# Edge features of a graph network: columns of 33 rows in two 64-row halves of the PE array, in place of three columns stacked on 99 rows

## The edit

Before, one matmul took three columns at once: their 33-row attributes were stacked on 99 rows, and the moving operand `we3` was a block-diagonal 99x384 matrix with We three times. After, each column has a matmul of its own, 33 rows by 128 moving columns against `we2`. The columns 0 to 3 and 8 of a group lie on partitions 0 to 32, the columns 4 to 7 on partitions 64 to 96, and `tile_position` sends each to the half of the array with those rows. Columns 0 to 3 go to bank 5, 4 to 7 to bank 6, 8 to bank 7 (before: three columns in each bank). The matmuls are issued in the order 0, 4, 1, 5, 2, 6, 3, 7, 8. TensorE waits once for all banks of a group and signals once after its last matmul; before it did both per bank. The attributes of a group are loaded as 97 rows by 5x128 f32, before as 99 rows by 3x128.

```diff
+def halves_of(n):
+    order = sorted(range(n), key=lambda j: (j // (2 * CB4), j % CB4, j // CB4))
+    halves = [[j for j in range(n) if (j // CB4) % 2 == h] for h in range(2)]
+    return [(j, (j // CB4) % 2, halves[(j // CB4) % 2].index(j)) for j in order]
+
+PAIRED = 1 + max(at for _, _, at in halves_of(EC))
...
 (sync engine)
-                sp.dma_start(attr[:, slot, 0:-(-n // ET), :], ins["in_attr3"][:, ds(ET * e, -(-n // ET)), :]).then_inc(
+                m = 1 + max(at for _, _, at in halves_of(n))
+                sp.dma_start(attr[:, slot, 0:m, :], ins["in_attr2"][:, ds(PAIRED * e, m), :]).then_inc(
                     s_attr[slot], 16)
...
 (scalar engine)
-                for q in range(-(-n // ET)):
-                    m = min(ET, n - ET * q)
+                for q in range(-(-n // CB4)):
+                    m = min(CB4, n - CB4 * q)
                     act.wait_ge(s_prime, 1)
-                    act.wait_ge(s_ef_mm, ET * e + (3 * ET + q + 1))
-                    A.activation(esum[:, slot, ET * q:ET * q + m, :].rearrange("p j f -> p (j f)"),
+                    act.wait_ge(s_ef_mm, EB * e + (3 * EB + q + 1))
+                    A.activation(esum[:, slot, CB4 * q:CB4 * q + m, :].rearrange("p j f -> p (j f)"),
                                  bank(5 + q)[:, 0:m * D], ACT.Relu).then_inc(s_ef, 1)
...
 (tensor engine)
-                for q in range(-(-n // ET)):
-                    pe.wait_ge(s_prime, 1)
-                    pe.wait_ge(s_ef, ET * e + (q + 1))
-                    T_.matmul(bank(5 + q)[:, 0:ET * D], attr[:, slot, q, :], we3, start=True, stop=True).then_inc(
-                        s_ef_mm, 1)
+                banks = -(-n // CB4)
+                pe.wait_ge(s_prime, 1)
+                pe.wait_ge(s_ef, EB * e + banks)
+                for j, half, at in halves_of(n):
+                    mm = T_.matmul(bank(5 + j // CB4)[:, j % CB4 * D:j % CB4 * D + D],
+                                   attr[HALF * half:HALF * half + AE, slot, at, :], we2[HALF * half:HALF * half + AE, :],
+                                   start=True, stop=True, skip_group_check=True, tile_position=(HALF * half, 0))
+                mm.then_inc(s_ef_mm, banks)
```

More of the change, by code:

```diff
@@ L69 @@
 EC = 9
-ET = 3
+CB4 = 4
+EB = 3
+HALF = 64
 EG = -(-(-(-E // P)) // EC)
-NT = -(-(-(-E // P)) // ET)
 EL = -(-E // P) - EC * (EG - 1)
+NT = EB * (EG - 1) + -(-EL // CB4)
 ETURNS = [NB // 3, (EG - 2 - 3 * (NB // 3)) // 3]
@@ L277, in gnn_kernel @@
         rows_flat = rows_g[:].rearrange("p r q f -> p (r q f)")
-        attr = rows_flat[0:ET * AE, 0:3 * ET * P].rearrange("p (s q e) -> p s q e", s=3, q=ET)
-        we3 = rows_flat[0:ET * AE, 3 * ET * P:4 * ET * P]
+        attr = rows_flat[0:HALF + AE, 0:3 * PAIRED * P].rearrange("p (s q e) -> p s q e", s=3, q=PAIRED)
+        we2 = rows_flat[0:HALF + AE, 3 * PAIRED * P:3 * PAIRED * P + D]
         esum = run[:].rearrange("p r q f -> p (r q f)")[:, 0:3 * EC * D].rearrange("p (s j f) -> p s j f", s=3, j=EC)
@@ L324, in gnn_kernel @@
         s_same = sem("s_same")
-        s_we3 = sem("s_we3")
+        s_we2 = sem("s_we2")
         s_attr = [sem(f"s_attr{i}") for i in range(3)]
@@ L533, in _ @@
             sp.wait_ge(s_store1, 16 * NB + 16)
-            sp.dma_start(we3, ins["in_We3"]).then_inc(s_we3, 16)
+            sp.dma_start(we2, ins["in_We2"]).then_inc(s_we2, 16)
             def edge_rows(e, slot, use, n):
                 sp.wait_ge(s_prime, 1)
-                sp.wait_ge(s_ef_mm, ET * e + ET)
-                sp.dma_start(attr[:, slot, 0:-(-n // ET), :], ins["in_attr3"][:, ds(ET * e, -(-n // ET)), :]).then_inc(
+                sp.wait_ge(s_ef_mm, EB * e + EB)
+                m = 1 + max(at for _, _, at in halves_of(n))
+                sp.dma_start(attr[:, slot, 0:m, :], ins["in_attr2"][:, ds(PAIRED * e, m), :]).then_inc(
                     s_attr[slot], 16)
@@ L607, in _ @@
             pool.sem_inc(s_store1, 16)
-            pool.sem_inc(s_ef_mm, 3 * ET)
-            pool.sem_inc(s_ef, ET)
+            pool.sem_inc(s_ef_mm, 3 * EB)
+            pool.sem_inc(s_ef, EB)
             pool.sem_inc(s_erun, EP0)
@@ L861, in edge_chain @@
                     before = esum[:, slot, j - 1, :] if j else esum[:, (slot - 1) % 3, EC - 1, :]
-                    if j % ET == 0:
+                    if j % CB4 == 0:
                         dve.wait_ge(s_prime, 1)
-                        dve.wait_ge(s_ef, ET * e + (ET + j // ET + 1))
+                        dve.wait_ge(s_ef, EB * e + (EB + j // CB4 + 1))
                     dve.wait_ge(s_prime, 1)
@@ L1881, in _ @@
             pe.wait_ge(s_rows, 2)
-            pe.wait_ge(s_we3, 16)
+            pe.wait_ge(s_we2, 16)
             one, first = sums(0, 0)
@@ L1917, in _ @@
             beside_edges(pe, 1, one, edge_products, opening=first)
-            pe.wait_ge(s_ef, ET + NT)
+            pe.wait_ge(s_ef, EB + NT)
             pe.wait_ge(s_erun, EP0 + T)
@@ L2112, in lay_out @@
     attr[AE - 1] = 1.0
[L2113 to L2116, removed]
+    attr2 = np.zeros((2, HALF, EG, PAIRED, P), np.float32)
+    by_column = attr.reshape(AE, P, T)
+    for e in range(EG):
+        for j, half, at in halves_of(min(EC, T - EC * e)):
+            attr2[half, :AE, e, at] = by_column[:, :, EC * e + j]
     we = np.concatenate([a["L1_gnn_We"], a["L1_gnn_be"][None, :]])
-    we3 = np.zeros((ET, AE, ET, D), np.float32)
-    for j in range(ET):
-        we3[j, :, j] = we
+    we2 = np.zeros((2, HALF, D), np.float32)
+    we2[:, :AE] = we
     tile_dst = dst[:EP].reshape(T, P)
@@ L2135, in lay_out @@
         "in_last_rows": np.broadcast_to(np.stack([dst[:EP].reshape(P, T)[:, T - 1], prev[:, 0]]), (P, 2, P)),
-        "in_attr3": attr3.reshape(ET * AE, NT, P),
-        "in_We3": we3.reshape(ET * AE, ET * D),
+        "in_attr2": attr2.reshape(2 * HALF, EG * PAIRED, P)[:HALF + AE],
+        "in_We2": we2.reshape(2 * HALF, D)[:HALF + AE],
         "in_L0_W1T": a["L0_gnn_W1"].T,
```

## The program it belongs to

```python
edge_feat = jax.nn.relu(edge_attr @ We + be)       # (50000, 32) @ (32, 128)
messages = x[src] + edge_feat
agg = jax.ops.segment_sum(messages, dst, num_segments=x.shape[0])
h = (1.0 + epsilon) * x + agg
```

## The kernel as it stood

| | us |
|---|---|
| median of 3 runs | 3109.63 (3104.18 to 3110.64) |
| profiled execution, its own time | 3104.66 |
| its span | 3102.8 |
| PE / DVE / ACT busy in the span | 2313.8 / 1957.0 / 768.4 |
| line 1837, PE busy, 262 passes of 99x384 f32 | 95.6 |
| line 1441, ACT relu out of PSUM, from the waits in 463 to 608 us: waited for line 1837 | 117.7 |
| line 867, DVE running sum, 391 in all | 137.0 |

### One profiled run, no edit

The page is one execution under the profiler, slowest core; times in us unless marked ns, Lnnn a source line. Parts: engine busy times, 40 slices in busy tenths (PEclk is TensorE's granted clock), DMA queues, the critical chain, the costliest instruction groups (busy, mean ns, idle before and its releaser), DMA issues.

```text
span 3102.8 us, 46873 instructions
## 1 busy us (share of the span) xinstructions
PE 2313.8 (75%) x11918; PEld 1333.6 (43%) x11965; DVE 1957.0 (63%) x6054; ACT 768.4 (25%) x1597; POOL 1287.2 (41%) x1342
## 2 busy tenths in 40 slices
PE   6999869999896999765666777666667666666582
PEld 3444435675464656433333444333334433333351
DVE  8999766647535345655555786555557865555576
ACT  0245652252113112200000152111112621111122
POOL 4000000000300000777777627777775277777741
PEclk9999989999898999877777888777778887777796
DMA  4123338726652554655555316555553165555521
GB/s 136 64 106 127 128 147 253 240 72 234 216 179 88 185 174 165 210 195 196 202 196 196 117 62 210 202 199 188 196 202 99 65 224 203 195 196 202 189 81 42
DMA packets 151745, 510.51 MB, mean 165 GB/s; under 512 B 32178, under 2 KB 51664, under 8 KB 150720
## 3 DMA queue, kind: packets, MB, share of 16 engines
q1 hardware_dynamic: 94254, 348.26, 31.8%
q0 software_dynamic: 43536, 93.43, 10.7%
q10 hardware_dynamic: 13826, 67.12, 5.4%
HBM read 278.56 MB, written 230.13 MB: 164 GB/s over the span
## 4 chain that ended last, share of the span: by engine, by line
PE 32%; POOL 25%; DVE 14%; issue 12%; DMA 11%; ACT 4%; DVEq 1%; ACTq 0%
POOL rows_g L688 25%; PE psum L1805 13%; DMA rows_g<-a_dram,src_pt 9%; PE psum L1739 8%; DVE run L867 2%; PE psum L2059 2%; DVE run L1211 2%; DMA at_part<-part_now 2%; PE psum L1837 1%; DVE run L1208 1%; PE psum L1748 1%; PE psum L2036 1%; PE psum L1895 1%; DVE hs L1251 1%; PE psum L1904 1%
## 5 line engine op out<-in xcount | busy, mean ns | idle before, releaser
L688 POOL DMA_INDIRECT rows_g<-a_dram,src_pt x1173 | 1131.1, 964 | 812.4 <-DMA a_dram<-g 455.9
L1805 PE MATMUL psum<-hs,slab 128*128 128x384 bf16 x6600 | 1175.9, 339 | 52.7 <-DVE hs L849 46.4
L1805 PEld LDWEIGHTS psum<-hs,slab 128*128 128x128 bf16 x6600 | 673.5, 102 | 573.0 <-issue 185.5
L1208 DVE SCALAR_TENSOR_TENSOR run<-run,mask_pt,rows_g 128x128 f32<-128x128 f32 x1170 | 405.1, 346 | 595.1 <-DMA rows_g<-a_dram,src_pt 588.6
L1211 DVE SCALAR_TENSOR_TENSOR run<-run,mask_pt,rows_g 128x128 f32<-128x128 f32 x1170 | 402.4, 344 | 0.1
L1996 PE MATMUL psum<-identity,std_now 128*128 128x128 f32 x75 | 33.8, 450 | 459.6 <-ACT std_now L1625 459.6
L1739 PE MATMUL psum<-onehot_key,onehot_lane 128*128 128x512 bf16 (+1 forms) x1921 | 345.7, 334 | 12.2 <-issue 8.5
L796 DVE TENSOR_SCALAR onehot_key<-key_row,key_at 128x1600 bf16<-128x1600 f16 x492 | 309.5, 629 | 0.0
L1622 ACT ACT_TABLE_LOAD x48 | 61.6, 1283 | 714.2 <-DVE var_tmp L1172 714.2
L1739 PEld LDWEIGHTS psum<-onehot_key,onehot_lane 128*128 128x128 bf16 x1968 | 157.0, 98 | 185.8 <-DVE onehot_key L796 21.2
L1996 PEld LDWEIGHTS psum<-identity,std_now 128*128 128x128 f32 x75 | 13.3, 177 | 485.6 <-ACT std_now L1625 485.2
(11 more groups left out here) (336 smaller groups left out, 2678.9 us busy)
## 6 DMA issues: line engine op xcount, KB each, us to landing
slab<-at_part SPq DMA_DIRECT2D x200, 800.0 KB, 4.9
scan_dram<-run SPq DMA_DIRECT2D x291, 512.0 KB, 2.8
at_part<-part_now ACTq DMA_DIRECT2D x50, 800.0 KB, 4.0
sums_dram<-run ACTq DMA_DIRECT2D x43, 576.0 KB, 5.3
rows_g<-a_dram,src_pt POOLq DMA_INDIRECT x1173, 2.5
rows_g<-in_attr SPq DMA_DIRECT2D x43, 148.5 KB
a_dram<-g SPq DMA_DIRECT2D x15, 320.0 KB, 2.6
agg<-sel_dram SPq DMA_DIRECT2D x3, 1600.0 KB, 8.3
```

Source lines behind the costliest of these rows:

```text
L688: nc.gpsimd.indirect_dma_start(rows_g[:, k % RING, j, :], None, a_dram, bass.IndirectOffsetOnAxis(ap=src_pt[:, t:t + 1], axis=0)).then_inc ...
L1208: V.scalar_tensor_tensor(at[:, 0:D], before[:, 0:D], mark, rows, ALU.add, ALU.max).then_inc(s_run, 1)
L1805: T_.matmul(ps[:, 0:3 * D], counts[:, k * P:(k + 1) * P], hs[:, k, at:at + 3, :].rearrange("p s f -> p (s f)"), start=(k == 0), stop=False ...
```

## Measured

Run time went up by 9.2%.

| | before | after |
|---|---|---|
| median | 3106.90 us (4 runs) | 3393.22 us (4 runs, 3392.44 to 3396.39) |
| span of the profiled execution | 3102.8 us | 3390.5 us |
| rounds 0 and 1, first edge product to last, from the start of the first to that of the last (line 1837 / 1850) | 463.7 to 795.8, 332 us | 465.3 to 1083.3, 618 us |
| PE busy on the edge products | 95.6 us | 101.3 us |
| turn of TensorE in round 0 | 6.00 us | 13.6 us |

The ratio is 1.0923, with an interval of 1.0904 to 1.0942. The stretch with the edge products grew by 286 us, and the median by 286.3 us: all of the loss lies there. TensorE's busy time on the edge products grew by 6 us only. A turn of 13.6 us is the mean distance of the attribute loads at 494.60, 507.89, 522.13 and 535.50 us of the span.

A forecast was written before the change was run, and what follows sets the result against it. TensorE's 6.00 us turn bounds round 0; at about 5.2 us VectorE's 5.65 us would limit, gaining 24 x 0.35 = 8.4 us. With chance about 0.55 of enough overlap, less if partial, it forecast 7 us less: 3102.5 us, between 3090 and 3118.

The forecast's parts named there:

- the larger attribute load stays hidden behind its three buffers: Attribute load of each group: 97 rows of 5x128 against 99 of 3x128 should stay hidden behind its three buffers.
- The halves of the array work side by side: Edge products: nine columns cost five turns of two passes, 1.1 us against 1.93; chance about 0.55 of enough overlap.
- TensorE sets the pace of round 0, VectorE's own 5.65 us become the limit in its place, and 24 turns gain 8.4 us: Round 0: TensorE's turn falls from 6.00 to about 5.2 us, VectorE's 5.65 us then limits; gain 24 x 0.35 us.
- Round 1 gains nothing from a shorter TensorE turn: Round 1: ScalarE already waits for VectorE's sums, 22.6 us in all, so a shorter TensorE turn brings nothing.
- The later signal, once a group, costs nothing: TensorE's signal after a group's last matmul: the later signal is hidden behind the buffers of the group before.
- The strongest way to slower: Edge products: passes serial at 2.0 us, about 0.11 us per array-mode change; turn 6.3 us, 24 turns add 7 us, 3117 us.

## Review

### Why the prediction was wrong

The prediction gave 3102.5 us (3090 to 3118); the kernel took 3393.2 us. One step of it carried the miss, and two more were off by less.

- **The step that failed: the larger attribute load stays hidden behind its three buffers.** It did not, and it is the main cause of the whole outcome. The change makes the load 97 rows of 2560 bytes in place of 99 of 1536. Its packets ran one at a time: 1.03 in flight on average, against 4.5 before. 97 has no divisor between 2 and 16. At 0.102 us a packet that is 9.9 us for a group. If one DMA engine carries it all beside its share of slab and store (4.2 us: 0.76 of a 6.00 us turn, less 0.4 for the attributes), the estimate for a turn is some 14 us, where 13.6 us were measured; that one engine does so is argued from this sum, not shown. The slab loads are issued on the same queue and stood behind them: issuing one took 12 to 13 us in place of at most 0.45. With one row of zeros more, 98 rows, and nothing else different, the kernel took 3109.4 us. With 101 rows in place of 99 (101 has no such divisor either) and nothing else changed, the kernel before went from 3107 to 3238 us, in a single execution. Three buffers hide a latency; they do not hide a rate, and the load's rate had become more than a turn. The prediction gave the two shapes of the load and no reason beyond the buffers: it put the cost of the load at nothing without asking how its rows are dealt out.
- **The halves of the array work side by side: held.** Nine columns take 1.31 us with the matmuls alternating between the halves, 1.87 us with all columns of one half issued before those of the other, 1.93 us as three stacked matmuls (the forecast for the first was 1.1 us). With 98 rows in the load TensorE's turn fell from 6.00 to 5.48 us where nothing held it (forecast 5.2).
- **TensorE sets the pace of round 0, VectorE's own 5.65 us become the limit in its place, and 24 turns gain 8.4 us: wrong.** With 98 rows in the load the time was 0.10 per cent above that of the kernel before (interval 0.01 to 0.20), and VectorE's mean turn in round 0 rose from 6.06 to 6.16 us. The limit was a loop of VectorE and ScalarE, and it was there before the change, at 6.06 us against TensorE's 6.00: ScalarE stores a group's sums, in program order, before it takes the next group out of PSUM. I had read 0.25 us of waiting in VectorE's turn as time that a faster TensorE would give back, but ScalarE's relu was held by VectorE's own last group. The size was wrong too: I took one of VectorE's turns for all, and one in three is longer. With 98 rows and the stores on GpSimd's queue VectorE's mean turn is 5.86 us, not 5.65; against TensorE's 6.00 that is 0.14 us a turn or 3.4 us in 24, and round 0 was 2.8 us shorter with the halves than without (both with the stores moved). The forecast of 7 us did not follow from its own terms either: 8.4 us at the stated chance of 0.55 is 4.6 us, and a partial overlap would have had to give the rest.
- **Round 1 gains nothing from a shorter TensorE turn: held.** It took 151.9 us with the halves and 98 rows, 152.6 us before (one profiled execution of each). The reason given, that ScalarE waits for VectorE there, was only half of it: the stores were in the way there too, and moving them alone took 7 us off the round and 7.9 us off the kernel before (3101.8 against 3109.6 us). I had expected no change from that.
- **The later signal, once a group, costs nothing: not separated by a run, but small.** With 98 rows round 0 was 2.7 us longer than before (149.5 against 146.8 us). Of this 2.4 us are VectorE's mean turn, 0.10 us longer in 24 turns, and the first sum after a relu starts 0.10 us later since that relu has four columns in place of three. That the wider relu is the reason is argued from the timelines, not shown by a run. Another 0.4 us came once, at the first group: from the first edge product to the first sum it was 2.25 us in place of 1.85, where the later signal can have its part. With 98 rows the trace puts only two of ScalarE's waits in round 0 down to TensorE.

The strongest way to slower that was named, serial passes and a price at each change between the whole array and its halves, is not what happened. Even with all columns of one half before those of the other, at 0.10 us a pass, the kernel with 98 rows took 3110.2 us against 3109.4 us with the halves alternating.

### What to carry to other kernels

Count the rows of a load before its bytes: both row counts here without a divisor among 2 to 16 (97 and 101) put the whole load in single file, the three with one (98, 99 and 112) did not, and one row of padding took 284 us away. When all engines and the DMA share fall together and the queue that issues loads shows issues of many microseconds, look at the shapes of everything in that queue, not only at the load that is waited for. And a wait of 0.25 us before an operation is no measure of what a faster producer gives: follow it around, and see whether it comes back to the engine itself. Read it over several turns, too: here one turn in three was 0.3 to 0.5 us longer than the one that was read.

### What the runs showed of the hardware that was not expected

- Loads of 97 and 101 rows had 1.03 and 1.09 packets in flight, those of 98, 99 and 112 rows 5.5, 4.5 and 6.4. The Trainium skill, "DMA: Bandwidth & Descriptors", section "Why a DMA increments its semaphore by 16 and not by 1", says that the number of DMA engines is the largest one up to 16 that divides the slowest dimension of both sides of the transfer: 1 for 97 and 101 rows, 14 for 98, 11 for 99 and 16 for 112. The packets in flight agree with it: one for 97 and 101 rows, and 0.4 of 14, of 11 and of 16 for the others. Which engine carried them no run here shows.
- A load in single file lowers the shares that one looks at: 0.34 of the DMA engines busy where it was 0.76, TensorE's granted clock 0.75 where it was 1.00, and 122 GB/s where it was 242. None of them names the cause. (All over the same 144.1 us of the span.)
- Two 64-row halves of the array took nine 128-column f32 products in 1.31 us when the matmuls alternated between them, and 1.87 us when all of one half came before those of the other, weight loads included. The Trainium skill, "TensorEngine Tiling (Array Packing)", section "Tiling Modes", says that tiles can load weights and multiply in parallel and that a change of mode drains the engine. The first agrees. Of the second the traces show only a small price: from the start of a slab's last matmul to the first edge product 0.25 us (605.35 to 605.60), against 0.17 us with the three stacked matmuls (583.58 to 583.75).
